# Late pairs of a mixture-of-experts stage: both partial sums in SBUF and plain stores for three of the six pairs

## The edit

For pairs 82, 83 and 87 (`both`) both sums are loaded to SBUF. VectorE adds them to each other (`both_sums`), then adds the product from PSUM (`y_sum`), and the result is stored plainly, for pairs 82 and 83 by ScalarE's queue. The joins of the first two late pairs and the accumulating stores of their outputs are gone. All late outputs are written back over their sum in SBUF (`late_y`) instead of to yt, and the waits of `y_sum` for a slot of yt are gone. In the last pair the two sums are added after the copy of hT instead of before it. The waits for the end of the joins and of the accumulating stores move from GpSimd to SyncE.

```
+    def late_y(pair, i):
+        return sums[:, pair.h - H1, i]
+    ROOM_OF_FIRST = {0: LATE // 2, 1: LATE // 2 + 1, LATE // 2 - 1: LATE // 2 + 2}
+    LATE_STORES = 16 * 2 * 3
...                                   # SyncE
-        sp.dma_start(rows_of(SUM[0], end.t[0]), yt[:, end.slot(0)]).then_inc(s_last, 16)
-        sp.wait_ge(s_last, 32)
+        sp.dma_start(rows_of(SUM[0], end.t[0]), late_y(end, 0)).then_inc(s_last, 16)
+        wait(s_join, 16 * (EARLY // 2))
+        for r in range(4):
+            wait(s_lst[r], 16 * len([n for n in range(2, LATE // 2 - 1) if (H1 + n) % 2 == r // 2]))
+        sp.wait_ge(s_last, LATE_STORES)
...                                   # GpSimd
         def add_late(pair):
-            if not pair.summed:
-                wait(s_join[pair.h - H1], 16)
             for i in range(2):
                 wait(s_y, 2 * pair.h + i + 1)
-                pool.dma_start(rows_of(SUM[0], pair.t[i]), yt[:, pair.slot(i)], accum_op=ALU.add).then_inc(s_lst[pair.slot(i)], 16)
+                pool.dma_start(rows_of(SUM[0], pair.t[i]), late_y(pair, i), accum_op=ALU.add).then_inc(s_lst[pair.slot(i)], 16)
         wait(s_yp, H1)
-        load_sum(1, 2, 2, s_sl[2])
         for n in range(2):
-            join(EARLY + 2 * n, n)
-        load_sum(1, 3, 3, s_sl[3])
+            for o in (1, 0):
+                load_sum(o, n)
         for m in range(LATE // 2 - 1):
+            if m < 2:
+                load_sum(1, 2 + m)
             for t in (4 * m, 4 * m + 2):
-                join(t, 2)
+                join(t)
             if m == 1:
                 for n in range(4, LATE // 2):
-                    load_sum(1, n, n, s_sl[n])
+                    load_sum(1, n)
             if m == 2:
-                load_sum(0, LATE // 2 - 1, 0, s_sl0)
-            add_late(Pair(H1 + m, (H1 + m) // 2, (H1 + m) % 2))
-        for n in range(2):
-            wait(s_join[n], 16)
-        wait(s_join[2], 16 * (EARLY // 2))
-        for r in range(4):
-            wait(s_lst[r], 16 * ((LATE // 2 - 1 + (r < 2) * ((LATE // 2 - 1) % 2)) // 2))
+                load_sum(0, LATE // 2 - 1)
+            if m >= 2:
+                add_late(Pair(H1 + m, (H1 + m) // 2, (H1 + m) % 2))
...                                   # ScalarE
+        def store_late(pair):
+            for i in range(2):
+                act.wait_ge(s_y, 2 * pair.h + i + 1)
+                act.sem_inc(s_acg, 1)
+                act.dma_start(rows_of(SUM[0], pair.t[i]), late_y(pair, i)).then_inc(s_last, 16)
...
-            if before.exists and not before.summed:
+            if before.exists and not before.late:
                 y_out(before)
...
+            if before.late and before.both:
+                store_late(before)
...                                   # VectorE
-        def sums_of_last():
-            n = LATE // 2 - 1
-            dve.wait_ge(s_sl0, 16)
-            dve.wait_ge(s_sl[n], 16)
-            dve.tensor_tensor(sums[:, n], sums[:, n], sums[:, 0], ALU.add).then_inc(s_both, 1)
+        def both_sums(pair):
+            n = pair.h - H1
+            dve.wait_ge(s_sl[n], 32)
+            dve.tensor_tensor(sums[:, n], sums[:, n], sums[:, ROOM_OF_FIRST[n]], ALU.add).then_inc(s_both, 1)
         def y_sum(pair):
             n = pair.h - H1
             dve.wait_ge(s_yp, pair.h + 1)
-            if pair.h == H2 - 1:
-                dve.wait_ge(s_both, 1)
+            if pair.both:
+                dve.wait_ge(s_both, {0: 1, 1: 2, LATE // 2 - 1: 3}[n])
             else:
                 dve.wait_ge(s_sl[n], 16)
             for i in range(2):
-                dve.wait_ge(s_lst[pair.slot(i)], 16 * (n // 2))
-                dve.tensor_tensor(yt[:, pair.slot(i)], ps_y[:, i], sums[:, n, i], ALU.add).then_inc(s_y, 1)
+                dve.tensor_tensor(late_y(pair, i), ps_y[:, i], sums[:, n, i], ALU.add).then_inc(s_y, 1)
...
-            if before.exists and before.summed:
+            if before.late:
+                if before.both:
+                    both_sums(before)
                 y_sum(before)
-            if is_at(pair, H2 - 1):
-                sums_of_last()
...
         hT_out(end)
+        both_sums(end)
         y_sum(end)
```

More of the change, by code:

```diff
@@ L1399, in feed_forward @@
     s_add = [sem(f"f_y_added{i}") for i in range(2)]
[L1400 to L1403, removed]
+    s_join = sem("f_second_sum_added")
+    s_sl = [sem(f"f_sums_loaded{n}") for n in range(LATE // 2)]
+    s_both = sem("f_both_sums")
     s_lst = [sem(f"f_late_y_added{r}") for r in range(4)]
@@ L1422, in __init__ @@
             self.late = known and h >= H1
-            self.summed = known and h >= H1 + 2
+            self.both = known and h in (H1, H1 + 1, H2 - 1)
             self.j = [(h - H0) * 2 + i for i in range(2)] if self.kind == ROUTED else None
@@ L1610, in gpsimd, with join, load_sum @@
             wait(s_add[i], 16 * (NR // 2))
-        def join(t, n):
+        def join(t):
             rows = slice(t * P, (t + 2) * P)
             pool.dma_start(SUM[0][rows], SUM[1][rows], accum_op=ALU.add,
-                           max_dma_last_dim=8192).then_inc(s_join[n], 16)
-        def load_sum(o, n, to, s):
+                           max_dma_last_dim=8192).then_inc(s_join, 16)
+        def load_sum(o, n):
             t = EARLY + 2 * n
-            pool.dma_start(sums[:, to], SUM[o][t * P:(t + 2) * P].rearrange("(t p) d -> p t d", p=P)).then_inc(s, 16)
+            to = n if o == 1 else ROOM_OF_FIRST[n]
+            pool.dma_start(sums[:, to], SUM[o][t * P:(t + 2) * P].rearrange("(t p) d -> p t d", p=P)).then_inc(s_sl[n], 16)
         def add_late(pair):
-            if not pair.summed:
-                wait(s_join[pair.h - H1], 16)
             for i in range(2):
                 wait(s_y, 2 * pair.h + i + 1)
-                pool.dma_start(rows_of(SUM[0], pair.t[i]), yt[:, pair.slot(i)], accum_op=ALU.add).then_inc(s_lst[pair.slot(i)], 16)
+                pool.dma_start(rows_of(SUM[0], pair.t[i]), late_y(pair, i), accum_op=ALU.add).then_inc(s_lst[pair.slot(i)], 16)
         wait(s_yp, H1)
-        load_sum(1, 2, 2, s_sl[2])
         for n in range(2):
-            join(EARLY + 2 * n, n)
-        load_sum(1, 3, 3, s_sl[3])
+            for o in (1, 0):
+                load_sum(o, n)
         for m in range(LATE // 2 - 1):
+            if m < 2:
+                load_sum(1, 2 + m)
             for t in (4 * m, 4 * m + 2):
-                join(t, 2)
+                join(t)
             if m == 1:
                 for n in range(4, LATE // 2):
-                    load_sum(1, n, n, s_sl[n])
+                    load_sum(1, n)
             if m == 2:
-                load_sum(0, LATE // 2 - 1, 0, s_sl0)
-            add_late(Pair(H1 + m, (H1 + m) // 2, (H1 + m) % 2))
-        for n in range(2):
-            wait(s_join[n], 16)
-        wait(s_join[2], 16 * (EARLY // 2))
-        for r in range(4):
-            wait(s_lst[r], 16 * ((LATE // 2 - 1 + (r < 2) * ((LATE // 2 - 1) % 2)) // 2))
+                load_sum(0, LATE // 2 - 1)
+            if m >= 2:
+                add_late(Pair(H1 + m, (H1 + m) // 2, (H1 + m) % 2))
     def scalar(act):
@@ L1717, in scalar @@
         act.sem_inc(s_acg, 1)
-        act.dma_start(rows_of(SUM[0], end.t[1]), yt[:, end.slot(1)]).then_inc(s_last, 16)
+        act.dma_start(rows_of(SUM[0], end.t[1]), late_y(end, 1)).then_inc(s_last, 16)
     def vector(dve):
```

## The computation

```
x = x + attention(layernorm(x))              # 8 x 512 tokens, width 512
x = x + ffn(layernorm(x))

def ffn(x):                                  # T = 4096 tokens
    combine = top-4 of 16 experts, weights normalized
    routed, _ = scan(step, 0, experts)       # acc + c[:, None] * (silu(g) * u @ d_w.T)
    shared = (silu(x @ shared_gate_w.T) * (x @ shared_up_w.T)) @ shared_down_w.T
    return routed + shared
```

## The kernel as it stood

| what | value |
|---|---|
| time, median of 3 runs | 1960.85 us (1960.29 to 1961.43) |
| time of the profiled execution | 1964.42 us |
| its span | 1962.4 us |
| mean granted TensorE clock | 0.983 |
| busy over the span: PE, DVE, ACT, POOL | 96%, 52%, 50%, 47% |
| share of the chain that ended last: PE, ACT, DMA, DVE | 83%, 5%, 4%, 3% |
| the software queue (GpSimd's) | 41392 packets, 106.96 MB, 26.2% of 16 engines |

### One profiled run, no edit

One profiled execution on the slowest core, in us unless ns is written; L12 is line 12 of the kernel. 1 busy time (PEld: TensorE's weight loads), 2 busy tenths in 40 slices (PEclk: granted clock), 3 DMA queues, 4 the chain that ended last, 5 costly groups with the idle time before them and its releaser, 6 DMA issues.

```text
span 1962.4 us, 34945 instructions
## 1 busy us (share of the span) xinstructions
PE 1878.1 (96%) x9240; PEld 966.9 (49%) x9241; DVE 1024.2 (52%) x1989; ACT 981.8 (50%) x1919; POOL 925.8 (47%) x1131
## 2 busy tenths in 40 slices
PE   6799999999999999999999899999999999999995
PEld 5444445444544454454333454555555555555552
DVE  5667777878788778877887152222112211221111
ACT  3356776677667767776776532323332322232320
POOL 3533566676666766675543550333333333333342
PEclk9799999999999999999999999999999999999998
DMA  6423234534353435333442796677767776776679
GB/s 191 110 67 75 71 94 130 149 102 108 127 153 97 106 128 151 95 97 117 139 160 98 260 363 218 143 143 141 141 143 140 143 142 143 141 143 141 144 161 200
DMA packets 158486, 275.59 MB, mean 140 GB/s; under 512 B 28640, under 2 KB 64736, under 8 KB 155552
## 3 DMA queue, kind: packets, MB, share of 16 engines
q0 software_dynamic: 41392, 106.96, 26.2%
q1 hardware_dynamic: 108688, 147.61, 26.0%
q10 hardware_dynamic: 8288, 19.58, 2.9%
HBM read 143.55 MB, written 136.27 MB: 143 GB/s over the span
## 4 chain that ended last, share of the span: by engine, by line
PE 83%; ACT 5%; DMA 4%; DVE 3%; issue 2%; SPq 1%; POOL 1%; another core or an unknown queue 0%; DVEq 0%; POOLq 0%; ACTq 0%
PE ps_gu L1903 21%; PE ps_pv L1210 12%; PE ps_exp L1197 10%; PE ps_max L1183 9%; PE ps_y L1922 7%; PE ps_misc L1103 5%; PE ps_y L1926 4%; PE ps_x L1882 3%; ACT prob L723 3%; DVE mx L973 2%; PE ps_misc L1128 2%; PE ps_misc L1152 1%; DMA out<-yt 1%; PE ps_misc L1223 1%; PE ps_misc L1074 1%
## 5 line engine op out<-in xcount | busy, mean ns | idle before, releaser
L973 DVE TENSOR_REDUCE mx<-ps_max 128x2 f32<-128x1024 f32 x512 | 618.3, 1220 | 174.7 <-PE ps_max L1183 156.9
L723 ACT ACTIVATE prob<-ps_exp 128x512 f32<-128x512 f32 x1024 | 584.3, 597 | 155.5 <-PE ps_exp L1197 137.2
L1197 PE MATMUL ps_exp<-qs,ks 98*128 98x512 bf16 x1024 | 392.1, 384 | 24.9 <-ACT prob L723 19.9
L1903 PE MATMUL ps_gu<-wts_sb,xT 128*128 x1152 | 402.7, 493 | 0.5 <-issue 0.2
L1599 POOL DMA_INDIRECT out<-yt,idx x72 | 111.9, 1553 | 471.0 <-ACT yt L1672 464.4
L1183 PE MATMUL ps_max<-ks,qs 96*128 96x512 bf16 x1024 | 308.5, 383 | 9.9 <-DVE mx L973 5.1
L1776 DVE COPY hT<-ps_h 128x384 f32<-128x384 f32 x88 | 49.1, 558 | 469.9 <-PE ps_h L1912 397.3
L1903 PEld LDWEIGHTS ps_gu<-wts_sb,xT 128*128 128x128 f32 x1152 | 207.3, 190 | 169.9 <-issue 55.4
L1210 PE MATMUL ps_pv<-prob,vs 128*32 128x512 f32 x2048 | 252.6, 607 | 0.0
L1662 ACT ACTIVATE gs<-ps_gu 128x192 f32<-128x192 f32 x176 | 58.2, 330 | 370.9 <-PE ps_gu L1903 354.4
L1197 PEld LDWEIGHTS ps_exp<-qs,ks 98*128 98x128 bf16 x1024 | 99.6, 98 | 210.9 <-ACT prob L723 92.7
(11 more groups left out here) (191 smaller groups left out, 2150.9 us busy)
## 6 DMA issues: line engine op xcount, KB each, us to landing
xt<-rows_by_expert SPq DMA_DIRECT2D x144, 264.5 KB
dnr_sb<-in_dnr SPq DMA_DIRECT2D x144, 128.0 KB
qk_parts<-parts POOLq DMA_DIRECT2D x112, 120.0 KB, 3.5
qs<-qk_parts SPq DMA_DIRECT2D x64, 192.0 KB, 3.1
wts_sb<-in_wts ACTq DMA_DIRECT2D x12, 1024.0 KB, 8.7
x_sb<-in_x SPq DMA_DIRECT2D x16, 512.0 KB
qs<-qk_parts SPq DMA_DIRECT2D x64, 128.0 KB, 3.0
x_plus_memory<-am SPq DMA_DIRECT2D x16, 512.0 KB
```

What stands on the lines that cost most here:

```text
L723: act.activation(prob[:, s, q], ps_exp[:, q % 2], ACT.Exp, scale=SCALE).then_inc(s_exp, 1)
L973: dve.tensor_reduce(mx[:, k % 2, 4 * s + 2 * p:4 * s + 2 * p + 2], ps_max[:, p], AX_X, ALU.max).then_inc(s_maxd, 1)
L1197: pe.matmul(ps_exp[:, q % 2], ks[0:ROWS + MROWS, kk, s * P:(s + 1) * P], qs[0:ROWS + MROWS, kk, q], start=True, stop=True).then_inc(s_sc, 1)
L1903: mm = pe.matmul(ps_gu[:, i, 0:2 * I], xT[:, i, d], w, start=(d == 0), stop=(d == DC - 1))
```

## A guess before measuring

The prediction took the bytes left for the DMA engines to bound the end: 1 us of DMA work, about 0.5 us of last stores, perhaps 0.5 us of final waits, 1960.85 - 2 = 1958.9 us; range 1955 to 1962.3.

## Measured

Change in run time: -0.34%.

The changed kernel takes 1953.95 us (median of 7, 1952.11 to 1954.81) against 1960.29 us (median of 7, 1957.23 to 1962.92) before: ratio 0.9966, 95% interval 0.9957 to 0.9976, or 6.7 us less. The profiled execution took 1952.7 us, with a span of 1950.8 us.

What follows compares the result with a forecast made beforehand.

Steps and rivals of the forecast that it cites:

- the bytes left for the DMA engines bound the end: Last 63 us: DMA engines full in nearly every slice from 1900.7 to 1956 us; TensorE, VectorE and queue order second.
- the change removes 9.8 us and adds 8.8 us of a full DMA: 1 us less: Late stage: two joins and four accumulating stores go, four loads and four plain stores come, at about 215 and 357 GB/s.
- one rate, 215 GB/s, for all accumulating traffic: Late stage: slices with joins and accumulating stores show 190 to 225 GB/s; about 215 was taken, against 357 for late loads.
- perhaps 0.5 us: End of the kernel: perhaps 0.5 us gained as SyncE instead of GpSimd waits last.
- some 5 us stand between the last landing and the end: End of the kernel: DMA engines full in nearly every slice until 1956 us, the span ending some 5 us later.
- the second last product out in time: No wait for a yt slot: second last pair's product out at about 1936 us, last product could start near 1938, not 1942.9.
- TensorE's next down product 4 to 5 us late: First late pair now needs two sums issued at 1899.86 us; next hT near 1910 rather than 1902, delay staying to the end.
- the last stores 1 to 2 us sooner: End of the chain: last stores 1 to 2 us sooner, in step with the DMA; counted as about 0.5 us.
- the gain is mostly given back: Chain: the earlier last product is mostly offset by the 4 to 5 us delay at the first late pair.
- The strongest way to slower: First sums land at 1911 us or later, TensorE idles 9 us, its clock falls, last stores 5 us late; slower: 0.10.

## Looking back

### Why the prediction was wrong

The kernel became 6.7 us faster, and 2 us were forecast. The main cause is DMA work, of which the change removed more time than was forecast: with only the loads and plain stores of the first two late pairs (and the loads moved ahead of the joins), the last DMA landed 63.3 us after the copy of the last routed pair instead of 68.0, with the last store issued as late as before, and the kernel took 0.9973 of the time. The second cause is the final waits: moved alone from GpSimd to SyncE, they brought the end 2.5 us sooner in the profile, and 1.8 us in the timed runs, whose interval reaches to no change. The two don't add up: by the profiles they are 5.7 and 2.5 us where the whole change won 6.2, as the first landed 1.2 us sooner than the changed kernel and part of the drain that the waits expose was already hidden in it.

**What bounds the end.** The prediction said that the bytes left for the DMA engines bound the end, and that TensorE, VectorE and the queue come second. This held. With the slots of yt freed, and the last pair's sums added after hT, but nothing else changed, the last stores went out 7.9 us sooner and the last landing stayed (68.2 us against 68.0). With one join of 0.52 MB left out of the changed kernel the landing came 2.9 us sooner (1.7 to 2.9 against the three profiles with the DMA work of the changed kernel), though the last store went out 2.7 us later.

**The price of the DMA work.** This is the step that failed: "the change removes 9.8 us and adds 8.8 us of a full DMA: 1 us less". Three runs with the changed DMA work landed at 63.3, 63.9 and 64.5 us, three with the old work at 68.0, 68.1 and 68.2: about 4.2 us less. The term that was too small is the work removed. Summed over the packet records and divided by 16 engines, which is an estimate, two joins and four accumulating stores took 6.2 + 5.7 = 11.9 us in these runs and not 9.8, while four loads and four plain stores took 5.8 + 2.8 = 8.6, close to the 8.8 of the forecast: 3.3 us less. Packet times overlap in part (the DMA shares below go up to 1.14), so these sums are rough.

The forecast took one rate, 215 GB/s, for all accumulating traffic, from slices of 2 us in which joins and accumulating stores were mixed. At its rates the exchange of four accumulating stores for plain ones is 4 x (0.262 MB / 215 GB/s - 0.262 MB / 357 GB/s) = 1.9 us; with these stores put back alone in the changed kernel the landing came 2.4 to 3.6 us later. The exchange of two joins for four loads is a loss at its rates, 4 x 1.47 - 2 x 2.44 = 1.0 us; that same run has this exchange and the old stores, and it landed 1.1 to 1.3 us sooner than the three with the old work, a gain. So some 2 us of the error lie with the joins and 0.5 to 1.7 with the stores, and single profiles that scatter by 1.2 us don't divide it more finely.

Windows over one kind of traffic show that late in the stage the bytes did move at nearly the rate of the forecast. In the kernel with the DMA work alone (columns: window, its length, busy time and instructions of PE, PEld, DVE, ACT, POOL, granted clock, DMA share, GB/s), the first window holds joins and the second accumulating stores:

```profile
1919.50:1923.50 4.00, 4.00 (x18) 2.46 (x17) 0.71 (x4) 1.42 (x3) 1.03 (x2) 1.00 1.07 222
1925.40:1927.40 2.00, 2.00 (x7) 1.14 (x6) 1.10 (x2) 0.00 (x0) 0.90 (x2) 1.00 1.14 220
```

Loads ran at 366 GB/s in the changed kernel, 1897 to 1902 us:

```profile
DMA packets 501, 1.83 MB, mean 366 GB/s; under 512 B 54, under 2 KB 54, under 8 KB 501
...
q0 software_dynamic: 501, 1.83, 99.5%
```

The start of the stage is another matter. In the kernel before, where the joins of the late pairs came first, with loads between them and SyncE's loads of x beside them, the engines were nearly full and moved less than in any seven microseconds after them (201 GB/s at the least):

```profile
1901.50:1908.50 7.00, 7.00 (x29) 3.79 (x28) 1.25 (x4) 2.02 (x5) 3.31 (x5) 1.00 0.95 191
```

The same seven microseconds behind the copy of the last routed pair, first with only the final waits moved and then with only the slots freed, show no more than 197 and 191, and in the changed kernel, which spends them on loads, 353:

```profile
1898.78:1905.78 7.00, 7.00 (x29) 3.79 (x28) 1.24 (x4) 2.02 (x5) 3.83 (x5) 1.00 0.93 197
```

```profile
1893.25:1900.25 7.00, 7.00 (x29) 3.79 (x28) 1.24 (x4) 2.03 (x5) 3.81 (x5) 1.00 0.91 191
```

```profile
1896.04:1903.04 7.00, 3.89 (x20) 2.54 (x18) 2.95 (x4) 0.00 (x0) 7.00 (x12) 1.00 1.00 353
```

The packet records show the same. The 8 KB packets of the first two joins took 716 to 782 ns on average in the three kernels with the old work, and 631 to 677 ns in the five with loads first; late in the stage all take 629. This fits a part of what the joins are short of in the sum. The change both took two joins away and moved the others behind the loads, and no run moved the joins alone, so how much each of the two is worth stays open.

**The final waits.** The prediction gave them "perhaps 0.5 us". They are worth 2.5 us at the end of the profile in the kernel before. Put back on GpSimd in the changed one they cost 1.5 us at the end and 2.1 us behind the landing. The prediction had seen that some 5 us stand between the last landing and the end, and did not ask what fills them: it is GpSimd's closing drain, 4.65 us once it begins, which had to wait until GpSimd itself had seen the last landing.

**The chain.** The prediction had the second last product out in time, TensorE's next down product 4 to 5 us late for the first sums, and the last stores 1 to 2 us sooner. The first pair's sums could be added 5.5 us after the first load was issued, and TensorE idled 3.2 us; in the other runs that load these sums first it idled 3.7 to 4.5 us. The last stores went out 4.4 us sooner in the changed kernel and 1.7 to 2.0 us sooner in its three variants (one join left out, four stores accumulating, final waits put back). The direction and nearly the size were right, but it does not matter to the end, and so "the gain is mostly given back" was wrong in its sense: there was no gain on this chain to give back.

**The clock.** The last product did become shorter, 3.06 us instead of 5.18. In the kernel before, TensorE had 6.4 us without work ahead of it, and the granted clock fell to its lower level, 1.2 GHz, in the window that holds the product (the columns are those above):

```profile
1935.00:1941.00 6.00, 1.55 (x8) 0.55 (x7) 1.13 (x2) 0.00 (x0) 0.90 (x2) 0.96 1.10 248
1941.00:1947.00 6.00, 4.09 (x6) 1.56 (x8) 1.85 (x3) 0.00 (x0) 1.36 (x2) 0.50 1.07 210
```

The Trainium skill, "TensorE: Matmul & The Clock Gate", in its part on the clock gate, says that an idle TensorE falls to 1.2 GHz and returns to 2.4 GHz when busy. The trace agrees: 0.50 after 6.4 us without work, and 1.00 through the last product of the changed kernel, after 1.4 us:

```profile
1935.16:1938.20 3.04, 3.04 (x8) 0.98 (x8) 1.08 (x1) 0.00 (x0) 1.22 (x2) 1.00 1.15 216
```

The clock and the gap ahead of it also account for the last stores of the three variants, which went out 2.4 to 2.7 us later than those of the changed kernel. Behind the early gap the down product ran at the full clock in the changed kernel, 1.98 us after 3.2 us without work. In the variants it took 3.4 to 3.5 us, after 4.0 to 4.5 us. The gap just ahead of a product doesn't settle it alone: in the run with the DMA work alone the last product took 3.43 us after a gap of 2.5.

**The strongest way to slower.** The prediction named a late landing of the first sums, 9 us of idle TensorE and last stores 5 us late. The idle time was 3.2 to 4.5 us. The clock did fall there in the variants, and it cost the last stores some 1.5 us; but last stores that were 4.7 us later (59.7 against 55.0 us, in the run with the DMA work alone) did not delay the last landing.

### What to carry to other kernels

Where DMA is full until the end, price the change in engine time for each kind of transfer, by its packets' time or in windows that hold one kind only, and price the start of the stage by its own window: at one rate from mixed slices this exchange came to 1 us, and it measured about 4.2. A finished chain was worth nothing here while a queue still had work, so an earlier last store should not be counted before the queues are. Look at the closing instructions of the block: the engine with the long drain should not be the one that waits for the last DMA (2.5 us here, of 1960).

### What the runs showed of the hardware

- GpSimd's closing drain took 4.48 to 4.65 us in the four kernels in which GpSimd waited for the last landing of its queue first (before, slots freed, DMA work alone, waits put back). Where it had begun while DMAs still ran, it ended 1.9 to 2.2 us after SyncE's last wait for a landing in that queue (15.3 us long in the changed kernel, 17.5 in the one with the waits alone, 15.4 in the one with four stores accumulating). Counted from the last packet of GpSimd's own queue by the packet records, the drain ended 5.3 to 5.5 us behind it in the first four, and 2.7 to 2.9 us behind it in the other four, the one with a join left out among them.
- Accumulating stores of 256 KB moved 220 GB/s, and plain loads of 512 KB 366. By the packet records, an accumulating packet of 2 KB occupied a DMA engine for 178 ns, a plain one of the same size in ScalarE's queue for 87. The Trainium skill, "DMA: Bandwidth & Descriptors", under "Issuing engines are not separate DMA queues", says that DMAs of all issuing engines run on the same 16 DMA engines. The trace agrees: from 1904.5 to 1909 us in the changed kernel the packets of GpSimd's queue took 79.9% of the 16 engines, those of SyncE's 14.5% and of ScalarE's 7.3%, together all of them.
- Three profiles with the same DMA work landed within 1.2 us of each other (63.3 to 64.5 us), and three with the old work within 0.2 us.
